# The last turn of a four-layer attention kernel: sum spreads and output products in strips of 32 columns, and the first image's finish later

### Which function is being tuned?

```python
def _L3_conv_ref(x, gamma, beta, w_qkv, b_qkv, w_proj, b_proj):
    b, c, h, w = x.shape
    L = h * w
    xf = x.reshape(b, c, L)
    xn = _group_norm(xf, gamma, beta)
    qkv = jnp.einsum('oc,bcl->bol', w_qkv, xn) + b_qkv[None, :, None]
    ch = c // NUM_HEADS
    q, k, v = jnp.split(qkv, 3, axis=1)
    ...
    weight = jnp.einsum('bct,bcs->bts', q * scale, k * scale)
    weight = jax.nn.softmax(weight.astype(jnp.float32), axis=-1).astype(q.dtype)
    a = jnp.einsum('bts,bcs->bct', weight, v)
    hid = a.reshape(b, c, L)
    hid = jnp.einsum('oc,bcl->bol', w_proj, hid) + b_proj[None, :, None]
    return (xf + hid).reshape(b, c, h, w)

x = _L0_conv_ref(x, ...)   # one head, group norm and SiLU ahead
x = _L1_conv_ref(x, ...)   # 4 heads, gains ahead, a gate behind
x = _L2_conv_ref(x, ...)   # 8 heads
x = _L3_conv_ref(x, ...)   # 8 heads, group norm ahead
```

### Which lines change?

The spread of a unit's sums and the output products of image 1 are each written as four matmuls of 32 output columns in four column strips of TensorE, with the helper `strips` that the scores use already, instead of one matmul of 128 columns. The finish of image 0 begins with 8 idle steps and is laid over 100 points instead of 88: 38 steps over 100 points, where it was 30 over 88. By `Alongside`'s rule its first step moves from the 1st point to the 22nd, its first output product from the 77th to the 90th and its second from the 83rd to the 95th.

```diff
--- before.py
+++ after.py
@@ -184,7 +184,7 @@
 
 LONE_FROM = (2 * STEPS[1] - LATE_POINTS[1]) // 2 + 2
 SPARE_POINTS = [8, 4, 8, 8]
-LAST_SPARE = 40
+LAST_SPARE, LAST_WAIT = 28, 8
 
 
 
@@ -406,7 +406,7 @@
             for turn in range(TURNS):
                 layer, points = slot_layer(turn + 1)[1], POINTS[slot_layer(turn)[1]]
                 if turn == TURNS - 1:
-                    along = Alongside(finish(0), FINISH_STEPS, points - LAST_SPARE)
+                    along = Alongside(finish(0), LAST_WAIT + FINISH_STEPS, points - LAST_SPARE)
                 elif layer >= 2:
                     along = Alongside(enter(turn + 1), ENTER_STEPS[layer], points, AHEAD, LATE_POINTS[slot_layer(turn)[1]])
                 else:
@@ -592,6 +592,7 @@
                 yield from out_project(key, s, [w_out[layer][:, g, :] for g in range(QUADS)], 4)
 
             def finish(s):
+                yield from idle(LAST_WAIT)
                 yield from finish_mix(f"finish{s}", s, 3)
 
             mixes, bank_mixes = [0], [0]
@@ -762,7 +763,7 @@
 
                 pe.wait_ge(S["mix_out"], t["mix_out"].value(MIXES - UNITS[3] + u + 1))
                 spread_at.append(take_side("spread_taken", u + 1, BESIDE_HOLD))
-                pe.matmul(spread_at[u], w["sums"], y[1][:, bank(u)], start=True, stop=True).then_inc(S["spread_full"], 1)
+                strips(spread_at[u], w["sums"], y[1][:, bank(u)]).then_inc(S["spread_full"], 1)
 
             def turn_denominators(u):
 
@@ -789,7 +790,7 @@
 
                 pe.wait_ge(S["unit_scaled"], t["unit_scaled"].value(2 * g + i + 1))
                 beside = use_beside("finish1", f"out{i}") if g == 0 else beside_at["finish1", f"out{i}"]
-                ins = pe.matmul(beside[:, :], w_out[3][:, g, :], y[1][:, bank(2 * g + i)], start=g == 0, stop=g == QUADS - 1)
+                ins = strips(beside, w_out[3][:, g, :], y[1][:, bank(2 * g + i)], g == 0, g == QUADS - 1)
                 if g == QUADS - 1:
                     ins.then_inc(S["beside_full"], 1)
 
```

### Where does the old version spend its time?

The page is one execution under the profiler, slowest core; times in us unless marked ns, Lnnn a source line. Parts: engine busy times, 40 slices in busy tenths (PEclk is TensorE's granted clock), DMA queues, the critical chain, the costliest instruction groups (busy, mean ns, idle before and its releaser), DMA issues.

```text
span 650.8 us, 15230 instructions; the slowest of 8 cores (646.2 to 650.8 us)
## 1 busy us (share of the span) xinstructions
PE 591.2 (91%) x6529; PEld 247.9 (38%) x6529; DVE 500.3 (77%) x915; ACT 424.9 (65%) x546; POOL 75.9 (12%) x82
## 2 busy tenths in 40 slices
PE   5889899988878788999999999999999999999896
PEld 4445455332422222534443334343334343334222
DVE  3553456776687996899999778999788999998551
ACT  3464456786793335787777678776668676677671
POOL 3000030030060000050000205000304100012000
PEclk9999999998996779999999999999999999999996
DMA  5000042034080000061000006200003400000000
GB/s 163 0 2 1 1 161 97 1 125 134 2 195 2 2 2 1 3 157 44 3 3 6 3 3 148 52 2 6 3 3 91 108 3 5 5 3 3 34 2 32
DMA packets 12551, 26.08 MB, mean 40 GB/s; under 512 B 2980, under 2 KB 3236, under 8 KB 12356
## 3 DMA queue, kind: packets, MB, share of 16 engines
q1 hardware_dynamic: 12196, 25.04, 13.9%
q10 hardware_dynamic: 288, 0.08, 0.1%
HBM read 2.65 MB, written 1.05 MB: 6 GB/s over the span
## 4 chain that ended last, share of the span: by engine, by line
PE 66%; DVE 16%; issue 7%; ACT 5%; POOL 3%; DMA 2%; ACTq 0%; DVEq 0%; POOLq 0%
PE side_ps L471 20%; PE mix_ps L753 14%; PE score_ps L471 14%; DVE row_max L1508 8%; PE side_ps L476 3%; PE mix_ps L721 3%; PE score_ps L682 3%; PE score_ps L678 2%; DVE probs L1643 2%; PE mix_ps L742 2%; ACT probs L1332 2%; ACT probs L1326 1%; PE side_ps L721 1%; PE side_ps L707 1%; DMA k_wide<-k_low 1%
## 5 line engine op out<-in xcount | busy, mean ns | idle before, releaser
L1508 DVE TENSOR_REDUCE row_max<-side_ps 128x1 f32<-128x512 f32 x489 | 306.7, 680 | 37.3 <-PE side_ps L471 33.8
L1332 ACT ACTIVATE probs<-score_ps 128x1024 f32<-128x1024 f32 x256 | 249.7, 1022 | 88.2 <-PE score_ps L471 88.0
L471 PE MATMUL side_ps<-k_wide,q_wide 96*32 96x512 bf16 x1956 | 195.7, 386 | 11.3 <-DVE row_max L1508 5.7
L471 PE MATMUL score_ps<-q_wide,k_wide 98*32 98x512 bf16 x2048 | 179.4, 380 | 3.1 <-ACT probs L1332 2.8
L753 PE MATMUL mix_ps<-probs,v_pad 128*32 128x512 f32 x1024 | 132.7, 592 | 0.8 <-ACT probs L1332 0.8
L1326 ACT ACTIVATE probs<-probs,row_shift 128x1024 f32<-128x1024 f32 x68 | 77.9, 1146 | 56.9 <-DVE probs L1643 56.5
L1643 DVE TENSOR_SCALAR_CACHE_REDUCE probs<-score_ps 128x1024 f32<-128x1024 f32 x68 | 82.4, 1217 | 25.1 <-PE score_ps L682 14.2
L471 PEld LDWEIGHTS side_ps<-k_wide,q_wide 96*32 96x32 bf16 x1956 | 54.2, 95 | 114.3 <-DVE row_max L1508 49.7
L471 PEld LDWEIGHTS score_ps<-q_wide,k_wide 98*32 98x32 bf16 x2048 | 57.5, 97 | 80.5 <-issue 33.8
L682 PE MATMUL score_ps<-k_wide,q_wide 128*128 128x512 f32 x128 | 56.5, 524 | 13.0 <-DVE probs L1643 10.4
L682 PEld LDWEIGHTS score_ps<-k_wide,q_wide 128*128 128x128 f32 x128 | 23.0, 210 | 49.2 <-DVE probs L1643 25.5
(11 more groups left out here) (172 smaller groups left out, 507.5 us busy)
## 6 DMA issues: line engine op xcount, KB each, us to landing
q_wide<-q_high SPq DMA_DIRECT2D x20, 256.0 KB
k_wide<-k_high SPq DMA_DIRECT2D x20, 256.0 KB
q_wide<-q_high SPq DMA_DIRECT2D x4, 512.0 KB
k_wide<-k_high SPq DMA_DIRECT2D x4, 512.0 KB
q_wide<-q SPq DMA_DIRECT2D x4, 512.0 KB
k_wide<-k SPq DMA_DIRECT2D x4, 512.0 KB
weights_sb<-weights SPq DMA_DIRECT2D x1, 1168.0 KB, 10.3
x_in<-x SPq DMA_DIRECT2D x2, 512.0 KB, 5.2
```

What stands on the lines that cost most here:

```text
L471: ins = pe.matmul(tile[rows, :], left[:, rows], right, start=start, stop=stop, tile_position=(0, 32 * strip))
L1332: act.activation(probs[:, n % RING, :], score_ps[n % 2][:, :], ACT.Exp, scale=SCALE[layer]).then_inc(S["probs_ready"], 1)
L1508: vec.tensor_reduce(row_max[s][:, i:i + 1], tile[:, :], AX.X, ALU.max).then_inc(S["max_taken"], 1)
```

### What were the times without the change?

| what | value |
| --- | --- |
| time, median of 3 runs | 689.78 us (652.83 to 708.96) |
| time of the profiled execution | 652.59 us |
| its span, slowest core (core 5) | 650.8 us (cores 646.2 to 650.8) |
| TensorE matmul busy | 591.2 us (91%) |
| VectorE busy | 500.3 us (77%) |
| ScalarE busy | 424.9 us (65%) |
| TensorE on the chain that ended last | 66% |
| VectorE, issue, ScalarE on that chain | 16%, 7%, 5% |

### What was expected?

TensorE bounds the last turn up to about 600 us; from 612 us it alternates with ScalarE. Strips and tail 1.3, plus collision 1.4, minus bank 0.3, give 2.4 us off 652.6 us: 650.2 us, range 646.7 to 653.4.

### Faster or slower?

Change in run time: -0.62%.

Over 10 runs of each kernel the changed one has a median of 649.99 us and the kernel before 653.95 us. The ratio is 0.9938 with a 95% interval of 0.9923 to 0.9953, so the change takes off 3 to 5 us. Two runs of the kernel before (689.78 and 708.96 us) were executions in the chip's slow state and stand outside this ratio. The profiled execution took 647.6 us, its spans are 642.0 to 645.8 us (646.2 to 650.8 before).

The account below looks back on a forecast made before the run.

Parts of the forecast that it names:

- A whole spread against a strip group, 0.2 us each, three on the path: Last turn's TensorE chain: a whole spread holds it 1.06 us, four strips 0.86 us; three spreads save 0.6 us.
- the first half product: Output product of the first half: four whole passes in 1.91 us against 2 x 0.86 in strips, saving 0.2 us.
- The tail, 0.5 us by doubling 0.86 us for the clock: Behind the last mix: two products of 1.91 and 2.09 us become 1.72 us each at clock 0.50, saving about 0.5 us.
- The collision of the residual with the last maxima, 1.4 us: Around 601 to 610 us TensorE waits behind a maximum and the residual on VectorE; moving the products saves about 1.4 us.
- The second spread would wait for a bank that the first residual frees, 0.3 us against: Last turn, with 3.36 us divisions on VectorE beside both residuals: the second spread's wait for its bank costs 0.3 us.
- The prediction's path to a slower kernel near 655 us: Residuals queue behind 3.36 us reciprocals, TensorE waits 1 to 2 us twice at the bank, ScalarE starves, vacated stretch gives nothing.

### Why was the prediction right in its direction and total, and too small in its gain?

**The main cause.** In the first two of four quarters of the last turn, 24.69 and 23.19 us in the kernel before, TensorE is busy for 22.86 and 23.16 us and VectorE, which computes row maxima, for 23.34 and 21.01 us. There an extra piece on VectorE can make TensorE wait. The change takes VectorE's pieces for the first image away from places where TensorE waited for them, and it takes the drag of whole matmuls out of the stretch behind. The last turn, measured between ScalarE's first and last copy of a finished mix, went from 91.43 to 88.09 us. Of these 3.34 us the strips give 1.24 us (with the strips alone it took 90.19 us) and the move of the first image's finish 2.10 us on top of them (2.34 us when it is made alone). By the quarters in which they stand, the 2.10 us are 1.44 us for the two output products and their residuals, 0.64 us for the inversion of the denominators and 0.02 us for the four spreads of the inverses. Outside the turn only about 0.2 us is seen: the tail behind the last copy took 8.9 us and takes 8.7 us on core 0.

**The total came out, the gain did not.** The prediction had 650.2 us and the median is 649.99 us, but that is luck: it took off 2.4 us from 652.6 us, where ten runs of the kernel before have a median of 653.95 us. The base was 1.35 us too low and the gain 1.56 us too small, and the two errors cancel. The measured ratio of 0.9938 (0.9923 to 0.9953) is a gain of 3 to 5 us, and a gain of 2.4 us lies outside it. What failed is the sum, in these terms:

- *A whole spread against a strip group, 0.2 us each, three on the path.* The mechanism held, the size was too small: 0.3 us each. The prediction compared the length of two pieces of the chain, 1.06 and 0.86 us, and left out that the score group ahead of the whole matmul holds TensorE for 0.31 us instead of 0.22 us. The price stood in the two loops that it had read: 5.12 us with a whole spread and 3.96 us without is 1.16 us, not 1.06 us. With a strip spread the loop takes 4.82 us. The loop with the first half product went from 5.98 to 5.68 us, also 0.3 us where 0.2 us was forecast. So the strips gave 1.24 us in this stretch where 0.8 us was forecast. The Trainium skill, "TensorEngine Tiling (Array Packing)", section "Tiling Modes", states that changing the tiling mode drains TensorE, while changing only the tile does not. By that rule, the gap of 0.09 us ahead of a whole matmul agrees, as do the gaps around the inverse spreads below.
- *The tail, 0.5 us by doubling 0.86 us for the clock.* A product that stands alone is hardly shorter in strips, at either clock. At a granted clock near 1.00 the second half's two products took 0.96 and 1.14 us whole and 0.99 and 1.11 us in strips. At 0.50 they took 1.91 and 2.09 us whole (core 5 before) and 1.87 us (changed kernel, core 4, below) and 1.98 us in strips (core 5 of the kernel with the strips and only the inversion moved). The 0.86 us is the distance to the next group's start in a stream of strips; with nothing behind it a group has to be waited for to its end. The matmuls that spread the inverted sums back, strips already, fell from 1.05 to 0.92 us at the full clock now that strips stand ahead of them. So the tail gave 0.2 us.

```profile
637.46 1.87 PE side_ps L471 x8
639.33 1.36 PE side_ps L784 x32
...
641.45 1.11 PE side_ps L471 x8
```

  On that core the last product took 1.11 us because the clock was back at 1.00; that, and not the strips, is most of what the slowest core's tail gained (12.0 to 10.4 us).
- *The collision of the residual with the last maxima, 1.4 us.* It was real, and its size was about right: a wait of TensorE of 1.24 us, gone in the changed kernel and in every run with late products. With the products late, and the inversion where it was, the two quarters in which they stand took 1.44 us less.
- *The second spread would wait for a bank that the first residual frees, 0.3 us against.* It does, by 0.3 us, and these are inside the 1.44 us, so collision and bank together were forecast at 1.1 us. TensorE and VectorE of the changed kernel, core 0:

```profile
613.73 1.14 PE L754 MATMUL mix_ps<-probs,v_pad 128*32 128x512 f32 x8
614.89 1.07 PE L471 MATMUL side_ps<-y_all,weights_sb 128*32 128x512 f32 x8
```

```profile
609.99 3.36 DVE L1496 RECIPROCAL x_in<-side_ps 128x512 f32<-128x512 f32 x1 [3.83 <-PE side_ps L471]
613.39 0.69 DVE L1498 TENSOR_TENSOR y_all<-y_all,x_in 128x512 f32<-128x512 f32 x1
614.00 1.40 DVE L1481 SCALAR_TENSOR_TENSOR xs<-side_ps,worked_out,xs 128x512 f32<-128x512 f32 x2
```

  The first residual queues behind the 3.36 us reciprocal. The spread starts 1.16 us behind the start of the mix, where 0.86 us is the rule, and 0.89 us behind the start of the first residual. In all four kernels with strips and late products it is 0.89 us behind the residual, also in one where it is only 1.02 us behind the mix, so it is the residual that releases it. The prediction's path to a slower kernel near 655 us, waits of 1 to 2 us twice at the bank, did not occur.
- *Left out altogether: the inversion.* The diff moves it from the 18th to the 37th point. The prediction counted the two output products only. In the kernel before, its five operations hold VectorE from 560.09 to 561.61 us, right behind the negation of a unit's maxima, and TensorE waits 1.20 us; in the changed kernel it stands apart from a negation and TensorE waits 0.61 us:

```profile
562.26 0.40 PE L471 MATMUL side_ps<-k_wide,q_wide 96*32 96x512 bf16 x4 [1.20 <-DVE row_max L1508]
...
606.66 0.40 PE L471 MATMUL side_ps<-k_wide,q_wide 96*32 96x512 bf16 x4 [1.24 <-DVE xs L1477]
```

```profile
572.67 0.40 PE L471 MATMUL side_ps<-k_wide,q_wide 96*32 96x512 bf16 x4 [0.61 <-DVE row_max L1512]
```

  The wait shrank by 0.59 us. The changed kernel is 0.64 us faster over the turn than one with products and spreads late and the inversion at the 18th point. With only the inversion moved, to the 28th point, the wait fell to 0.56 us and the first quarter of the turn by 0.48 us, but the whole turn only by 0.05 us: there a cast on VectorE ran into a multiplication on GpSimd and took 0.71 us instead of 0.17 us, and the second quarter grew by 0.44 us. A run with the inversion alone late and without that collision was not made.
- *Also left out: the four inverse spreads,* from the 47th to 65th point to the 64th to 79th. Their place gave nothing, as they cost the same at either. But they cost TensorE more than their columns. In the kernel before, on core 0:

```profile
579.08 1.03 PE L753 MATMUL mix_ps<-probs,v_pad 128*32 128x512 f32 x8
580.05 0.39 PE L471 MATMUL side_ps<-q_high,pick_b 12*32 12x512 bf16 x4
580.37 0.40 PE L471 MATMUL side_ps<-k_wide,q_wide 96*32 96x512 bf16 x4
```

  The mix gives way after 0.97 us where the rule is 0.86 us, and the spread of 12 rows after 0.32 us where a group of 96 rows takes 0.22 us. So one spread costs 0.43 us by these starts. By the quarters it is 0.46 to 0.47 us: three of them left the second quarter and took 1.40 us with them, and made the third 1.38 us longer.

The terms as measured are 1.24 us (strips) + 0.2 us (tail) + 1.44 us (products, bank wait included) + 0.64 us (inversion) + 0.02 us (spreads), 3.5 us in all, inside the measured 3 to 5 us.

### What carries over to other kernels?

A rule that lays steps evenly over points moves every step when one number changes. Here a shift of one spread by one point put a GpSimd multiplication across a VectorE cast, the quarter around it grew by 0.4 to 0.5 us in two kernels, and a run meant to price the inversion alone showed 0.05 us for it. Before a difference of two runs is put down to the piece that was meant to move, read in which stretch of the turn it arose; a piece that stands behind that stretch can't be its cause. Take the price of a piece from the start of the work before it to the start of the work behind it, or from the length of the whole loop, since the change between strips of different shape shows up in the neighbours. Between two events deep in the kernel that every core records, here two copies, a trace resolves 0.1 us where whole runs scatter by several.

### What was not expected of the hardware?

Groups of four strips with 12 rows among groups with 96 or more rows cost 0.43 us for 512 columns, against 0.22 us, by 0.1 us ahead of them and 0.1 us on them. In a stream of strips a float32 product of 512 columns costs 1.15 us whole and 0.86 us in strips, but alone 1.14 and 1.11 us. A VectorE cast of 128 x 16 float32 values to bf16 that started 0.7 us ahead of the end of a GpSimd multiplication took 0.71 us instead of 0.17 us and ended 0.03 to 0.04 us behind it, on all eight cores of two kernels. In the tail, where TensorE works in short pieces behind waits, cores of one execution stood at different granted clocks, and the tail cost accordingly: in the kernel before 8.9 us on core 0 and 12.0 us (650.8 - 638.78) on core 5, whose clock was 0.50 from 640 us on. That difference of 3 us is as large as the whole change. It adds to where a core stands when the last turn begins, 545.89 to 548.78 us over the eight cores, and the two together decide which core is the slowest.
